# Sinkhorn rounds in four groups of four tiles instead of three groups of four, six and six

**Trace summary.** The page is one execution under the profiler, slowest core; times in us unless marked ns, Lnnn a source line. Parts: engine busy times, 40 slices in busy tenths (PEclk is TensorE's granted clock), DMA queues, the critical chain, the costliest instruction groups (busy, mean ns, idle before and its releaser), DMA issues.

```text
span 662.8 us, 17142 instructions
## 1 busy us (share of the span) xinstructions
PE 605.1 (91%) x5412; PEld 430.6 (65%) x5412; DVE 457.4 (69%) x2266; ACT 302.2 (46%) x720; POOL 183.1 (28%) x256
## 2 busy tenths in 40 slices
PE   6999679599999999999999999999999997999618
PEld 2445445399588668768768858958867874465303
DVE  4875677154324218957956983996896897999995
ACT  2475476154244334324424415324333433989427
POOL 5568775243204203203202211320420320000000
PEclk9999789699999999999999999999999998999959
DMA  8879894946722652552382282273254228611102
GB/s 292 326 252 314 290 311 99 270 126 192 172 57 57 138 144 56 116 164 49 71 204 61 60 212 61 64 184 91 62 145 134 65 61 263 223 49 48 48 0 95
DMA packets 72960, 93.24 MB, mean 141 GB/s; under 512 B 43180, under 2 KB 50988, under 8 KB 72756
## 3 DMA queue, kind: packets, MB, share of 16 engines
q1 hardware_dynamic: 64820, 67.26, 34.8%
q0 software_dynamic: 4224, 16.88, 10.0%
q10 hardware_dynamic: 3840, 8.13, 3.8%
HBM read 74.33 MB, written 17.92 MB: 139 GB/s over the span
## 4 chain that ended last, share of the span: by engine, by line
PE 53%; DVE 20%; DMA 9%; issue 6%; ACT 5%; POOLq 3%; SPq 1%; POOL 1%; ACTq 0%; DVEq 0%
PE p_gu L1400 19%; PE p_y L1456 14%; PE p_y L1400 7%; DVE sums L1075 4%; DVE inv L1077 4%; DVE hr L1078 4%; DMA bg<-b_tab 3%; PE p_a L1478 3%; POOLq L582 2%; DMA stage<-in_wuT 2%; PE p_y L1672 2%; PE p_gu L1407 2%; PE p_a L1371 2%; DMA a0f<-in_a 1%; DMA b0g<-b_tab,quad_row 1%
## 5 line engine op out<-in xcount | busy, mean ns | idle before, releaser
L634 POOL TENSOR_TENSOR acts<-prod,acts 128x256 f16<-128x256 f32 (+1 forms) x88 | 65.3, 743 | 295.5 <-ACT acts L710 294.8
L1456 PE MATMUL p_y<-wd,acts 128*128 128x512 f16 (+1 forms) x528 | 118.1, 379 | 0.0
L1400 PE MATMUL p_gu<-xs,wg 128*128 128x256 f16 (+1 forms) x768 | 95.6, 275 | 9.2 <-DMA bg<-b_tab 8.9
L1078 DVE TENSOR_TENSOR hr<-hr,inv 128x48 f32<-128x48 f32 (+1 forms) x588 | 99.8, 210 | 0.0
L1077 DVE RECIPROCAL inv<-sums 128x12 f32<-128x12 f32 (+1 forms) x588 | 98.0, 208 | 0.0
L1075 DVE TENSOR_REDUCE sums<-hr 128x12 f32<-128x48 f32 (+1 forms) x588 | 97.3, 206 | 0.7
L1400 PE MATMUL p_gu<-xs,wu 128*128 128x256 f16 (+1 forms) x768 | 95.8, 275 | 0.0
L1159 DVE SCALAR_TENSOR_TENSOR prod<-p_gu,sil 128x256 f32<-128x256 f32 x64 | 27.2, 425 | 91.2 <-ACT sil L754 88.5
L1456 PEld LDWEIGHTS p_y<-wd,acts 128*128 128x128 f16 (+1 forms) x528 | 50.3, 98 | 56.5
L1400 PEld LDWEIGHTS p_gu<-xs,wg 128*128 128x128 f16 (+1 forms) x768 | 73.2, 102 | 18.9 <-issue 11.4
L1400 PEld LDWEIGHTS p_gu<-xs,wu 128*128 128x128 f16 (+1 forms) x768 | 72.5, 102 | 7.0
(11 more groups left out here) (195 smaller groups left out, 907.9 us busy)
## 6 DMA issues: line engine op xcount, KB each, us to landing
bg<-b_tab POOLq DMA_DIRECT2D x36, 344.0 KB, 7.4
bg<-b_tab SPq DMA_DIRECT2D x32, 344.0 KB, 7.3
ad<-a_tab SPq DMA_DIRECT2D x64, 88.0 KB, 2.4
ag<-a_tab SPq DMA_DIRECT2D x72, 64.0 KB
bd<-b_tab SPq DMA_DIRECT2D x64, 67.0 KB, 2.3
xT<-in_xT SPq DMA_DIRECT2D x4, 1024.0 KB, 9.1
base_tok<-room SPq DMA_DIRECT2D x14, 256.0 KB, 9.8
stage<-in_b1t SPq DMA_DIRECT2D x4, 816.0 KB, 11.6
```

What stands on the lines that cost most here:

```text
L634: pool.tensor_tensor(acts[0:m, 1, f, :], prod[0:m, (par * FT + f) % 2, :], acts[0:m, 0, f, :], ALU.subtract).then_inc(act_lo, 1)
L1078: yield nc.vector.tensor_tensor(h, h, inv[:, tiles].unsqueeze(3 if rows else 2).broadcast_to(shape), ALU.mult)
L1400: nc.tensor.matmul(slot[0:m, tab, :], w[:, sw, i, f * P:f * P + m], xs1[:, par, sx, i, :], start=(k == 0 and i == 0), stop=(k == 2 and i = ...
L1456: nc.tensor.matmul(p_y[:, t, :], acts[0:m, sx, i, t * P:(t + 1) * P], wd[0:m, sw, i, :], start=(i == 0 and k == 0), stop=False)
```

**Timings so far.**

- median of three runs: 663.75 us
- profiled execution: own time, span: 664.59 us, 662.8 us
- busy: TensorE, VectorE, ScalarE, GpSimd: 605.1, 457.4, 302.2, 183.1 us
- VectorE `sums`, `inv`, `hr`, 588 each: 97.3, 98.0, 99.8 us
- chain that ended last: PE, DVE: 53%, 20% of the span
- TensorE busy, 600-620, 620-630, 630-640 us: 20.0, 4.36, 0.00 us
- a pair of `hr` (three tiles each) beside a GpSimd product, and alone, in step 7: 0.79, 0.33 us

**Computes.**

```python
u = -logsumexp(Z + v[..., None, :], axis=-1)     # 50 times, Z = logits / 0.1
v = -logsumexp(Z + u[..., :, None], axis=-2)
...
H_res = (1.0 - g) * I + g * exp(Z + u[..., :, None] + v[..., None, :])
x_pre = einsum('btnc,btn->btc', x_streams, H_pre)
y = x_pre @ W_branch
x_mixed = einsum('btij,btjc->btic', H_res, x_streams)
out = x + x_mixed + einsum('btc,btn->btnc', y, H_post)
```

**Change tried.** Four groups of four tiles take the place of groups of four, six and six. Each of steps 2 to 7 has 42 half-rounds (three behind each slice `f` from 4 on, eleven ahead of `td_f`, ten behind `td_s`) instead of some 33. The first two groups are done in the steps, and 56 half-rounds of the third, all as pairs of two-tile chains. After the steps, the third group's other 42 half-rounds are one four-tile chain, in turn with one four-tile chain of the last group; then the third group is gated, and the last group's other 56 half-rounds are a pair of two-tile chains. Tiles 0 to 13 are mixed by ScalarE and TensorE, 14 and 15 by VectorE; tiles 12 to 15 wait for the last group.

```diff
@@ -49,14 +49,21 @@
 RING = 6
 
 
-GROUPS = ((0, 4), (4, 10), (10, 16))
-CHAIN_STEPS = ((2, 3, 4), (5, 6, 7))
-CHAIN_F = ((1, 0, 1, 0, 2, 2, 2, 2, 2, 2, 2), (1, 0, 1, 0, 2, 2, 2, 2, 2, 2, 2))
-CHAIN_DOWN = ((8, 9), (8, 9))
-TAIL_BESIDE = 60
+GROUPS = ((0, 4), (4, 8), (8, 12), (12, 16))
+CHAIN_F = (0, 0, 0, 0, 3, 3, 3, 3, 3, 3, 3)
+CHAIN_DOWN = (11, 10)
+HALF_ROUNDS = 2 * (ROUNDS - 1)
+IN_STEPS = (N1 - 2) * (sum(CHAIN_F) + sum(CHAIN_DOWN)) - 2 * HALF_ROUNDS
+IN_TAIL = HALF_ROUNDS - IN_STEPS
+CHAINS = (((0, 2), 0, HALF_ROUNDS), ((2, 4), 0, HALF_ROUNDS),
+          ((4, 6), 0, HALF_ROUNDS), ((6, 8), 0, HALF_ROUNDS),
+          ((8, 10), 0, IN_STEPS), ((10, 12), 0, IN_STEPS),
+          ((8, 12), IN_STEPS, HALF_ROUNDS), ((12, 16), 0, IN_TAIL),
+          ((12, 14), IN_TAIL, HALF_ROUNDS), ((14, 16), IN_TAIL, HALF_ROUNDS))
+THIRD, TWO_GROUPS, LAST = (4, 5), (6, 7), (8, 9)
 EARLY = GROUPS[-1][0]
 DIRECT = NT - 2 * T1
-ACT_LATE = 3
+ACT_LATE = 2
 TERMS = 4
 RMS_EPS = 1.1920929e-07
 
@@ -340,7 +347,7 @@
             ld_wn, wn_hi, wn_lo, wn_ps, wp_hi, wp_lo, ad_zero = (
                 sem(n) for n in "ld_wn wn_hi wn_lo wn_ps wp_hi wp_lo ad_zero".split())
             to_act, from_act, chain = (sem(n) for n in "to_act from_act chain".split())
-            round_step = [sem(f"round_step{h}") for h in range(2 * len(GROUPS))]
+            round_step = [sem(f"round_step{h}") for h in range(len(CHAINS))]
             xp_up, xp_ps, xp_sb, yb_ps = (sem(n) for n in "xp_up xp_ps xp_sb yb_ps".split())
             xb_ps, mixed = (sem(n) for n in "xb_ps mixed".split())
             y_kept = [sem(f"y_kept{p}") for p in range(2)]
@@ -390,7 +397,7 @@
 
             def late_sum(t):
 
-                return (p_gu[:, 0], p_gu[:, 1], p_m1)[t - EARLY - ACT_LATE]
+                return (p_gu[:, 0], p_m1)[t - EARLY - ACT_LATE]
 
             block = sems.enter_context(nc.Block())
 
@@ -1064,13 +1071,13 @@
                                             ALU.add).then_inc(to_act, 1)
                     dve.wait_ge(from_act, 5 * m + 2)
 
-                def half_rounds(group):
+                def half_rounds(group, begin, end):
 
 
                     tiles = slice(*group)
                     h = hr[:, tiles]
                     shape = [P, group[1] - group[0], 4, 4]
-                    for r in range(2 * (ROUNDS - 1)):
+                    for r in range(begin, end):
                         rows = r % 2 == 0
                         yield nc.vector.tensor_reduce(
                             sums[:, tiles], h if rows else h.rearrange("p t i j -> p t j i"), AX.X, ALU.add)
@@ -1079,23 +1086,37 @@
                             h, h, inv[:, tiles].unsqueeze(3 if rows else 2).broadcast_to(shape), ALU.mult)
 
 
-                halves = [half for a, e in GROUPS for half in ((a, (a + e) // 2), ((a + e) // 2, e))]
-                rounds = [half_rounds(half) for half in halves]
-                issued = [0] * len(halves)
-                whole = 6 * (ROUNDS - 1)
-
-                def advance(groups, k, beside=()):
-
-                    which = [h for g in groups for h in (2 * g, 2 * g + 1) if issued[h] < whole]
-                    for _ in range(min(3 * k, whole - min((issued[h] for h in which), default=whole))):
-                        for h in which:
+                rounds = [half_rounds(*chain_of) for chain_of in CHAINS]
+                issued = [0] * len(CHAINS)
+
+                def left(chains):
+
+                    begin, end = CHAINS[chains[0]][1:]
+                    return end - begin - issued[chains[0]] // 3
+
+                def advance(chains, k, beside=()):
+
+                    turns = iter(beside)
+                    for _ in range(3 * min(k, left(chains))):
+                        for h in chains:
                             if issued[h]:
                                 dve.wait_ge(round_step[h], issued[h])
                             next(rounds[h]).then_inc(round_step[h], 1)
                             issued[h] += 1
-                        next(iter(beside), None)
-                    for h in which:
+                        next(turns, None)
+                    for h in chains:
                         dve.wait_ge(round_step[h], issued[h])
+
+                def rounds_in_step(n, k):
+
+                    for g in range(n // 2):
+                        chains = (2 * g, 2 * g + 1)
+                        here = min(k, left(chains))
+                        if here:
+                            advance(chains, here)
+                            k -= here
+                            if g < 2 and not left(chains):
+                                gated(GROUPS[g])
 
                 def pre_streams(m, par):
 
@@ -1174,18 +1195,14 @@
                                 logits(n - 1, 1 - par)
                             if f == 3:
                                 x_pre(n - 1, 1 - par)
-                        for g, steps in enumerate(CHAIN_STEPS):
-                            if n in steps and (f >= 2 or n > steps[0]):
-                                advance((g,), CHAIN_F[g][f])
+                        rounds_in_step(n, CHAIN_F[f])
                         if f == 7:
                             take_a(n + 1)
                         if f == 9:
                             low_a(n + 1)
                     if n == 0:
                         folded_low()
-                    for g, steps in enumerate(CHAIN_STEPS):
-                        if n in steps:
-                            advance((g,), CHAIN_DOWN[g][0])
+                    rounds_in_step(n, CHAIN_DOWN[0])
                     dve.wait_ge(td_ps, n + 1)
                     wait(dve, td_hi, 2 * n)
                     nc.vector.tensor_tensor(
@@ -1197,12 +1214,7 @@
                     for copy in range(2):
                         nc.vector.tensor_tensor(td_s[:, :, :, 2 * copy + 1], td_f[:], td_s[:, :, :, 0],
                                                 ALU.subtract).then_inc(td_lo, 1)
-                    for g, steps in enumerate(CHAIN_STEPS):
-                        if n in steps:
-                            last = n == steps[-1]
-                            advance((g,), 2 * ROUNDS if last else CHAIN_DOWN[g][1])
-                            if last:
-                                gated(GROUPS[g])
+                    rounds_in_step(n, CHAIN_DOWN[1])
 
                 def lo(out, in_, high, done, scale=SCALE):
                     nc.vector.scalar_tensor_tensor(out, in_, scale, high, ALU.mult, ALU.subtract).then_inc(done, 1)
@@ -1350,11 +1362,11 @@
                 mean_square(N1 - 1, 1)
                 logits(N1 - 1, 1)
 
-                last = len(GROUPS) - 1
-                advance((last,), TAIL_BESIDE, pre_streams(N1 - 1, 1))
-                advance((last,), 2 * ROUNDS)
-                gated(GROUPS[last])
-                dve.wait_ge(tail_in[last], loaded[last])
+                advance(TWO_GROUPS, IN_TAIL, pre_streams(N1 - 1, 1))
+                gated(GROUPS[2])
+                advance(LAST, HALF_ROUNDS)
+                gated(GROUPS[3])
+                dve.wait_ge(tail_in[3], loaded[3])
                 finish(mixing(range(EARLY + ACT_LATE, NT), in_tail))
 
             @block.tensor
```

**Forecast.** TensorE was taken to bound the eight steps, then VectorE's chain and the tiles mixed after the last gate. Savings of 5.2 and 0.5 less 1 and 1 gave 3.7 us: 660.0 us, range 657.0 to 665.0.

**After the run.** Run time stayed within half a per cent, up by 0.33%.

The changed kernel takes 667.30 us, the median of 20 runs (665.06 to 670.14), beside 665.57 us for the kernel before in 20 runs. The ratio is 1.0033, with a 95% interval of 1.0021 to 1.0046: slower by 0.33%, 2.2 us between the means (the medians lie 1.7 us apart), where 3.7 us less had been forecast. The profiled executions lie 1 us to either side of their medians (668.34 and 664.59 us), so an account of the two traces has to explain 3.7 us, of which 2.2 us is the change as it is measured over many runs.

The account below looks back on a forecast made before the run.

Parts of the forecast that it names:

- the one on the steps: In each of six steps, longer VectorE work ahead of `td_f` would leave about no TensorE stall: 1 us for all.
- 2.0 us of room: In a step, the time between the end of `td_s` (551.18) and TensorE's use of it (553.14), set against added work.
- collisions with GpSimd: In such a step, most of five VectorE collisions, 0.46 us each, would be missed by the shorter operations.
- The count of the work ahead of `td_f`: Between x_pre and `td_f`, 32 pairs instead of 23: 22.4 against 17.7 us, so 4.7 us more a step.
- The rival named for a slower outcome: Collisions stay, each of six steps stalls TensorE about 2 us at `td_s`: 668 us; any slower outcome had chance 0.10.
- The tail after the gate: After the last gate, each path mixes two tiles instead of three, at 5.2 us a TensorE-path tile: 5.2 us saved.
- The two tiles that moved ahead of the gate: They would fill ScalarE's idle stretch, 623 to 642 us, provided the third group is gated near 603 us.
- The chain of half-rounds in the tail: On VectorE before the last gate, 98 pairs take 74.5 against 75.3 us, plus 0.35 for second gating: about 0.5 saved.
- VectorE's later end of the last step: The last step ends about 1 us later on VectorE, which delays the tail chain.

**Why the prediction was wrong.**

The main cause: with the change VectorE does 32 pairs of half-rounds between x_pre and `td_f` in each of steps 2 to 7. `td_s`, the split of `td_f` that TensorE transposes near the end of a step, comes too late, and TensorE, which had waited for anything at all only 3.0 us in the 318.7 us of these steps before the change, waits 6.3 us for it in all. That is more than the 4.6 us that the tail gained. With the same 42 half-rounds a step placed so that `td_s` is in time, and the tail untouched, the kernel ran at 0.9949 of the time before (661.90 us against 665.58) instead of 1.0033.

The step that failed is the one on the steps: "That leaves about no stall, at most a few tenths of a microsecond a step: 1 us for all." It set 4.7 us of added work ahead of `td_f` against 2.0 us of room, from the end of `td_s` to its use, and most of 2.3 us of collisions with GpSimd that would fall away. The place was right; the size was wrong. The wait measured 0.93 to 1.45 us a step, 6.3 us for all. Three things were in it:

- The count of the work ahead of `td_f` before the change took in the half-round at slice 2. That one stood ahead of a product for which VectorE waited for ScalarE in any case: 0.34 us of idle time before that product in step 7, and 1.04 us once the half-round was dropped. Dropping it freed nothing. Moving two half-rounds back into such idle places at slices 1 and 2, out of the stretch ahead of `td_f`, took the time from 1.0033 to 0.9973 of the kernel before (665.01 us against 666.93). For step 7 the true comparison was 32 x 0.70 = 22.4 against 22 x 0.77 = 16.9 us, 5.5 us more, not 4.7.
- The collisions of `hr` with GpSimd's products did mostly fall away. In step 7 six pairs of `hr` took 0.79 to 0.80 us before, 0.46 us too much each, and after only one was long (0.69). So 5.5 less 2.8 and plus 0.4 is 3.1 us, near the 2.9 us that the stretch grew by, against 2.0 us of room. The forecast let the room and the collisions cover everything and called the rest nothing; its own terms, 4.7 less 2.0 less 2.3, left 0.4 us a step, 2.4 us for all.
- Room and collisions were read from one kind of step and used for all six. Before the change there were five and six long pairs of `hr` in steps 5 and 7, one in step 6 and none in steps 2 to 4, where the chains had two tiles a half already. In steps 2 to 4 the ten added pairs were 10 x 0.70 = 7.0 us; some 2.5 us of idle time of VectorE and 3.61 us of room stood against them. Each of the six steps overran its room, by 0.9 to 1.4 us, as TensorE's waits show.

The rival named for a slower outcome, collisions that stay and 668 us, came near the time, but by luck: the collisions went, and the stall came without them.

The other terms:

- The tail after the gate was to save 5.2 us and saved 4.6 in the trace, 20.6 to 16.0 us. With one tile given back to ScalarE and TensorE the kernel took 672.85 us, at 1.0098 instead of 1.0033, 4.3 us more. The mechanism held. The first tile behind the gate took 6.05 us on TensorE instead of 5.53. The two tiles that moved ahead of the gate went into ScalarE's idle stretch, as forecast: it still stood idle for 9.29 us ahead of the last gate.
- The chain of half-rounds in the tail was to save 0.5 us and saved none (77.97 and 78.03 us). Two-tile halves ran at 0.70 us a pair as read from the steps. The pairs of four-tile chains took 0.86 us each (two from 608.27 to 609.99) where 0.84 had been estimated, 0.8 us more for the 42.
- VectorE's later end of the last step was put at 1 us. The tail chain began 8.3 us later, 0.6 us more than the product that ends the steps (7.7 us).
- The waits for `bg`, the rows gathered for the next step, had not been thought of: 1.6 us more than before. They took 4 to 5 us in the profiled executions of the two kernels that only moved half-rounds away from ahead of `td_f` (three behind `td_s`, 665.69 us; two into idle places, 665.01 us; both against 666.93). Those gained 3.5 and 4.0 us over the change where 5.3 and 6.7 had been expected. A step has a second limit close behind the first; what sets it is open.

The sum for the two profiled executions: 8.3 us later at the start of the tail chain, less 4.6 us behind the gate, is 3.7 us.

**What to carry to other kernels.**

When work moves onto an engine with idle time, count only what stands between the last point where that engine waits for others and the next point where the bound engine waits for it. Work in front of a wait, as long as it fits into the idle time, is free and returns nothing when it is removed; work behind the wait is paid in full once the room is used. Count it in every kind of step: here the room was 1.9 us in two steps and 3.6 us in four. The same 42 half-rounds a step with the same tail gave from 0.9949 to 1.0164 of the time before by their place alone. And a stall of 1 us is small beside a step of 53 us, but it is paid in every step, while the gain in the tail comes once.

**What the runs showed of the hardware.**

A short wait of TensorE can cost more than itself. With two more half-rounds a step moved ahead of `td_f` than in the change, the kernel took 678.03 us (1.0164 of the kernel before), and TensorE stood still for 2.33 to 2.85 us once a step. Behind the waits of 2.35, 2.44 and 2.85 us in steps 2, 4 and 6, the stretch from the first use of `td_s` to the last product of the step took 3.7 to 4.0 us instead of 2.3; behind 2.33 and twice 2.35 us in steps 3, 5 and 7 they did not. Windows of that kernel in step 2 (window: length, busy time of PE, PEld, DVE, ACT, POOL with the number of instructions, granted clock, DMA share, GB/s):

```profile
290.00:292.00 2.00, 0.14 (x1) 0.00 (x0) 1.08 (x8) 0.76 (x2) 0.00 (x0) 1.00 0.67 167
292.00:294.00 2.00, 1.52 (x8) 0.70 (x9) 1.99 (x18) 0.59 (x1) 0.00 (x0) 0.68 0.01 5
294.00:296.00 2.00, 2.00 (x6) 0.74 (x5) 2.00 (x19) 0.00 (x0) 0.00 (x0) 0.50 0.00 0
```

The granted clock is 0.50, the level of 1.2 GHz, from 294 to 296 us, behind an idle stretch that began near 290.1 us. The three falls cost 4.5 us together (3.97, 3.71 and 3.68 us less 2.28 each). That waits of 2.35 us stand on both sides means that their length alone does not tell when the clock falls.

A collision of VectorE with GpSimd is seen as whole instructions that wait. Before the change, in step 7, a GpSimd product ran from 525.32 to 526.00 us; the pair of `hr` that started at 525.28 ended at 526.07, after 0.79 us, where others took 0.33. `sums` and `inv`, which read one tile, took 0.30 to 0.38 us a pair throughout the step. The Trainium skill, in "SBUF — State Buffer", section "SBUF: two separate sides", says that the two engines share a pair of ports under an exclusive lock, and that a VectorE operation with two SBUF inputs and a GpSimd operation that reads SBUF exclude each other for the whole instruction.
